# A decoder layer on one core: a new order of steps, one transposed tile of maxima, both value halves in one bank

### What does this kernel compute?

```python
x = x + latent_attention(layernorm(x))          # causal, one head, 32 wide, 4 small products
x = x + xattn(layernorm(x), ctx, ctx, mask)     # 32 query heads in 8 groups, head size 8, causal
x = x + moe(layernorm(x))                       # 32 experts, top 8 cut at a cumulated 0.8

def xattn(Q, K, V, attention_mask, w_q, w_k, w_v, w_o, b_o):
    G, HG, HD = 8, 4, 8
    q = (Q @ w_q.T).reshape(B, S, G, HG, HD)
    k = (K @ w_k.T).reshape(B, S, G, HD)
    v = (V @ w_v.T).reshape(B, S, G, HD)
    scores = jnp.einsum('bnghd,bmgd->bnghm', q, k) / jnp.sqrt(HD)
    scores = jnp.where(attention_mask == 0, -inf, scores)
    scores = jnp.where(causal, scores, -inf)
    attn = jax.nn.softmax(scores, axis=-1)
    out = jnp.einsum('bnghm,bmgd->bnghd', attn, v).reshape(B, S, D)
    return out @ w_o.T + b_o
```

### What does the change do?

1. `AT`, the order of every engine's list, is laid out anew. Among TensorE's steps, kT now stands right after mx2 instead of after mx5, and oT, r8, r9 and r17b stand at other places between the maxima.
2. mx0 to mx2 wait for the first half of the queries, mx3 to mx5 for the second, where mx0 waited for both.
3. The maxima lie in one 128x128 tile `NM` (four blocks of 32 columns) instead of four tiles. Step c makes one transpose instead of four. ScalarE's copy out of it is now four copies of 256 elements instead of one of 1024, and s0 starts after two of them, s2 after all four.
4. The two halves of the value product gather in one PSUM bank: each weight slice is 32 columns, with zeros where the other half's groups lie (`va`, `vaL`, of 2 x 144 columns, `vaL` no longer inside `PT`). There is one copy out (128x512) instead of two, four transposes back instead of eight, one reciprocal and one multiplication instead of two each. The columns of `o_nat` come out in another order, and the rows of `w_o` are put in that order on the host.

```diff
@@ -19,6 +19,7 @@
 KEEP = 0.8
 H = 64
 VW = 66
+VP = P + 16
 NTOK = NB * P
 SLOTS = NTOK // P
 NFULL = NTOK * SENT // P
@@ -45,29 +46,28 @@
 C1 = 3 * P + 4 * DC + NG
 C2 = P + NE + NE + NFULL + SLOTS + NE + 4 + TOP + NB + 1
 
-PERIOD = 18.74
+PERIOD = 18.81
 AT = {
-    "PE": {"r4": -3.9, "r6": 0.5, "r7": 3.5, "kv": 5.8, "r8": 6.8, "r9": 7.9, "r11": 9.9, "r12": 11.9, "kT": 12.6, "r13": 15.3,
-           "wqs": 16, "r15": 18.5, "r16": 20.4, "r17": 23.7, "r17b": 25.7, "mx0": 27.1, "mx1": 27.7, "mx2": 28.4, "mx3": 29.2, "mx4": 30.1, "mx5": 31,
-           "c": 32.9, "s0": 34.5, "s1": 35.6, "s2": 36.1, "s3": 36.6, "s4": 37.1, "s5": 37.6, "pv0": 38.6, "pv1": 41.3,
-           "vt0": 42.9, "vt1": 44.9, "oT": 48, "wo": 50.8, "xT": 56.9, "lg": 59.3, "T0": 60.5 + (NB - 1) * PERIOD, "T1": 61 + (NB - 1) * PERIOD, "rk": 62.9, "la1": 74.5 + (SEEN - 1) * PERIOD,
-           "la2": 80 + (SEEN - 1) * PERIOD, "la3": 86.2 + (SEEN - 1) * PERIOD},
-    "ACT": {"mk": -7, "r7": 5.7, "kv": 6.3, "r8": 7.3, "r10": 8.2, "r11": 9.3, "r12": 12, "kT": 12.5, "r15": 18.9, "r16": 21.4,
-           "r17": 24.6, "r17b": 26.4, "c": 33.8, "s0": 34.9, "s1": 36.4, "s2": 37, "s3": 37.6, "s4": 38.1, "s5": 39.4, "pv0": 40, "pv1": 41.8,
-           "oT": 47.9, "xT": 57.8, "g1": 60.1, "xt0": 60.5 + (NB - 1) * PERIOD, "xt1": 61 + (NB - 1) * PERIOD},
-    "DVE": {"r1": -17.3, "mi": -9.85, "r4": -3.1, "r5": -1.1, "r6": 1.1, "r7": 4.8, "mk": 6, "kv": 7.6, "r9": 8.6, "r10": 14.1, "r13": 16.1,
-           "wqc": 17, "r16": 22.2, "mx0": 27.9, "mx1": 28.6, "mx2": 29.3, "mx3": 30.2, "mx4": 31, "mx5": 31.8,
-            "vt0": 43.5, "vt1": 45.4, "wo": 51.8, "n3": 55.7, "g1": 58.7, "g2": 60.6, "g3": 61.3, "g4": 61.5, "g5": 61.8, "g6": 62.1,
-           "po": 62.9, "g7": 64, "g8": 73.7, "g9": 74.2, "g10": 75.2, "g11": 75.4, "g12": 75.6, "g13": 75.8, "la1": 77.4 + (SEEN - 1) * PERIOD,
-           "la2": 83 + (SEEN - 1) * PERIOD, "la3": 86.5 + (SEEN - 1) * PERIOD},
-    "POOL": {"r1": -12, "r4": -2.2, "r7": 3.9, "r13": 17.4, "kL": 29.5, "r17": 46.3, "wo": 51.5, "xT": 60, "sc0": 74.6, "sc1": 77.4, "sc2": 80.5,
-           "sc3": 82.6, "sc4": 84.5, "sc5": 86.4, "sc6": 87.7},
-    "SP": {"ldx": -6.0, "ldc": -2.0, "n3": 42.5, **{f"w{n}": 25.0 + 12.0 * n for n in range(10)}}}
+    "PE": {"r4": -5.91, "r6": -1.46, "r7": -0.51, "kv": 3.16, "r8": 4.61, "r9": 6.02, "kT": 8.89, "r11": 8.94, "r12": 10.8, "r13": 13.12,
+           "wqs": 13.68, "r15": 15.01, "r16": 16.98, "r17": 20.32, "mx0": 23.55, "r17b": 24.03, "mx1": 25.07, "mx2": 27.6, "mx3": 28.39,
+           "mx4": 29.47, "mx5": 29.72, "c": 31.72, "s0": 32.59, "s1": 33.46, "s2": 33.52, "s3": 34, "s4": 34.2, "s5": 35.41, "pv0": 36.43,
+           "pv1": 37.02, "vt": 42.14, "oT": 44.01, "wo": 50.41, "xT": 54.23, "lg": 54.95, "rk": 60.6, "la1": 320.4, "la2": 324.37, "la3": 327.58,
+           "T0": 341.19, "T1": 351.47},
+    "ACT": {"mk": -7.48, "r7": 4.01, "kv": 4.56, "r8": 6.69, "r10": 7.27, "r11": 8.91, "kT": 10.22, "r12": 10.46, "r15": 14.71, "r16": 19.85,
+           "r17": 22.99, "r17b": 25.6, "c": 30.89, "s0": 31.29, "s1": 31.9, "s2": 33.65, "s3": 34.08, "s4": 34.96, "s5": 38.4, "pv1": 38.77,
+           "oT": 46.22, "xT": 57.11, "g1": 57.29, "xt0": 346.55, "xt1": 347.22},
+    "DVE": {"r1": -19.84, "mi": -17.36, "mk": -10.38, "r4": -3.58, "r5": -1.67, "r6": -0.12, "r7": 1.74, "kv": 4.67, "r9": 4.69, "r10": 14.48,
+           "r13": 15.93, "wqc": 16.63, "r16": 19.59, "mx0": 23.69, "mx1": 24.85, "mx2": 25.91, "mx3": 28.65, "mx4": 29.77, "mx5": 31.1, "vt": 41.67,
+           "wo": 51.81, "n3": 54.59, "g1": 55.99, "g2": 56.51, "g3": 57.19, "g4": 57.78, "g5": 59.91, "po": 60.41, "g6": 61.12, "g7": 68.87,
+           "g8": 71.35, "g9": 71.63, "g10": 71.85, "g11": 72.47, "g12": 73.41, "g13": 74.65, "la1": 323.38, "la2": 324.33, "la3": 327.24},
+    "POOL": {"r1": -17.68, "r4": -3.42, "r7": -1.4, "r13": 15.66, "kL": 17.28, "r17": 45.27, "wo": 50.73, "xT": 52.46, "sc0": 73.38, "sc1": 73.69,
+           "sc2": 73.96, "sc3": 76.16, "sc4": 76.2, "sc5": 76.66, "sc6": 82.43},
+    "SP": {"ldx": -25.94, "ldc": -21.07, "n3": 35.45, **{f"w{n}": 25.0 + 12.0 * n for n in range(10)}}}
 ONCE = {"mi", "mk", "wqs", "wqc", "la1", "la2", "la3", "T0", "T1", "xt0", "xt1"} | {f"w{n}" for n in range(10)}
 ORDER = {e: [(s, b) for _, s, b in sorted((at + PERIOD * b, s, b) for s, at in steps.items() for b in range(NB) if s not in ONCE or b == 0)] for e, steps in AT.items()}
 
-READ = {"kv": ("klo", 1), "kT": ("KA", 1), **{f"mx{u}": ("rmax", u + 1) for u in range(6)}, "c": ("Q3c", 1),
-        **{f"s{i}": ("e", i + 1) for i in range(6)}, **{f"vt{n}": ("on", n + 1) for n in range(2)},
+READ = {"kv": ("klo", 1), "kT": ("KA", 1), **{f"mx{u}": ("rmax", u + 1) for u in range(6)}, "c": ("Q3c", 2),
+        **{f"s{i}": ("e", i + 1) for i in range(6)}, "vt": ("on", 1),
         "oT": ("oT2_sb", 1), "wo": ("x2", 1), "xT": ("xT_sb", 1), "lg": ("eall", 1), "rk": ("pt", 1),
         "la1": ("grp", 2), "la2": ("cums", 1), "la3": ("lists", 2)}
 USES = [(s, b) for s, b in ORDER["PE"] if s in READ]
@@ -149,12 +149,12 @@
         kN3 = [k[:, :, 0:CR].rearrange("p f (t c) -> p f t c", t=3) for k in kN]
         KA_all = sb("KA", [P, 2 * NG * P], f32r)
         KA = [KA_all[:, p * NG * P:(p + 1) * NG * P].rearrange("p (g m) -> p g m", g=NG) for p in range(2)]
-        va = two("va", [P, NG * (HD + 1) + 32])
-        va_g = [v[:, 0:NG * (HD + 1)].rearrange("p (g d) -> p g d", g=NG) for v in va]
-        NM = sb("NM", [P, HG, P])
+        va, vaL = two("va", [P, 2 * VP]), two("vaL", [P, 2 * VP])
+        va_g = [v[:, :].rearrange("p (n w) -> p n w", n=2)[:, :, 0:P].rearrange("p n (k c) -> p n k c", c=32) for v in va]
+        vaL_g = [v[:, :].rearrange("p (n w) -> p n w", n=2)[:, :, 0:P].rearrange("p n (i k c) -> p n i k c", k=2, c=32) for v in vaL]
+        NM = sb("NM", [P, 4, 32])
         PT = sb("PT", [P, NG, HG, P])
         KL = sb("KL", [P, NG * H], f32r)
-        vaL = [PT[:, 6, 2 * p:2 * p + 2, :].rearrange("p h n -> p (h n)") for p in range(2)]
         VC = sb("VC", [P, 2, HG, P])
         rdx = two("rdx", [P, NG * HG])
 
...
         names = ("wsum w_tok w_first w_kv w_small w_more w_con wgu wd mcol setup_v setup_g setup_p folded zw "
                  "cen mv1 xeps c mvc rsc chat chatT chT qkv rc rsn qk v_sb qkT qkT_sb "
...
@@ -352,13 +352,14 @@
             pool.wait_ge(S["mv1"], 1)
             gp.tensor_scalar(xeps[0][:, :], mv["ln1"][0][:, 1:2], EPS, EPS, ALU.add, ALU.mult).then_inc(S["xeps"], 1)
             for p in range(2):
-                gp.memset(va[p][:, NG * (HD + 1):], 0.0).then_inc(S["setup_g"], 1)
+                gp.memset(va[p][:, :], 0.0).then_inc(S["setup_g"], 1)
                 gp.memset(vaL[p][:, :], 0.0).then_inc(S["vl"], 1)
                 pool.wait_ge(S["vl"], 3 * p + 1)
-                for u in range(2):
-                    gp.memset(vaL[p][u * H:u * H + H, :].rearrange("p (n c) -> p n c", c=H)[:, :, 32 * u + HD:32 * u + HD + 1], 1.0).then_inc(S["vl"], 1)
-                    pool.wait_ge(S["vl"], 3 * p + 2 + u)
-                gp.memset(va_g[p][:, :, HD:HD + 1], 1.0).then_inc(S["setup_g"], 1)
+                for k in range(2):
+                    gp.memset(vaL_g[p][k * H:k * H + H, :, :, k, HD:HD + 1], 1.0).then_inc(S["vl"], 1)
+                    pool.wait_ge(S["vl"], 3 * p + 2 + k)
+                pool.wait_ge(S["setup_g"], 12 + 4 * p)
+                gp.memset(va_g[p][:, :, :, HD:HD + 1], 1.0).then_inc(S["setup_g"], 1)
                 gp.memset(ev[p][:, NE:], -5.0).then_inc(S["setup_g"], 1)
                 gp.memset(rowb[p][:, ROW:], 0.0).then_inc(S["setup_g"], 1)
             gp.memset(e7[:, SENT:], -5.0).then_inc(S["setup_g"], 1)
@@ -511,12 +512,12 @@
                     act.wait_ge(S["setup_g"], 19)
                 if b >= 2:
                     act.wait_ge(S["pv"], nth("pv", b - 2, 2))
-                copy(va_g[b % 2][:, :, 0:HD], o[:, GD:2 * GD].rearrange("p (g d) -> p g d", g=NG))
+                copy(va_g[b % 2][:, :, :, 0:HD], o[:, GD:2 * GD].rearrange("p (n k d) -> p n k d", n=2, k=4))
                 if b == 0:
                     act.wait_ge(S["vl"], 6)
-                for u in range(2):
-                    last = copy(vaL[b % 2][u * H:u * H + H, :].rearrange("p (n c) -> p n c", c=H)[:, :, 32 * u:32 * u + HD],
-                                o[0:H, GD:2 * GD].rearrange("p (n two d) -> p n two d", two=2, d=HD)[:, :, u, :])
+                for k in range(2):
+                    last = copy(vaL_g[b % 2][k * H:k * H + H, :, :, k, 0:HD],
+                                o[0:H, GD:2 * GD].rearrange("p (n i k d) -> p n i k d", n=2, k=2, d=HD)[:, :, :, k, :])
                 last.then_inc(S["va"], 1)
 
             def kT(b):
@@ -531,7 +532,12 @@
 
             def c(b):
                 act.wait_ge(S["cT"], nth("cT", b))
-                copy(Q2[b % 2][CR:MR, :, :, :, :].rearrange("p f a h n -> p f (a h n)"), ring_bank("c", b)[CR:MR, :].unsqueeze(1).to_broadcast([MR - CR, 2, HG * P])).then_inc(S["Q3c"], 1)
```

(94 more changed lines are left out.)

### What does the profiler show before the change?

One profiled execution on the slowest core, in us unless ns is written; L12 is line 12 of the kernel. 1 busy time (PEld: TensorE's weight loads), 2 busy tenths in 40 slices (PEclk: granted clock), 3 DMA queues, 4 the chain that ended last, 5 costly groups with the idle time before them and its releaser, 6 DMA issues.

```text
span 587.1 us, 13730 instructions
## 1 busy us (share of the span) xinstructions
PE 510.1 (87%) x3369; PEld 409.8 (70%) x3369; DVE 386.6 (66%) x1890; ACT 335.6 (57%) x837; POOL 337.1 (57%) x492
## 2 busy tenths in 40 slices
PE   4789999999999999999876998999999989997850
PEld 2667777777777777777554766887888877776640
DVE  4446887777787777777656554354555548777885
ACT  3467767776767777776432444455565555554430
POOL 4112276666767666676666777465666656564660
PEclk9989999999999999999975999899999999999995
DMA  6422338722221222211114788676546688987854
GB/s 207 134 83 55 126 122 252 188 91 92 93 92 76 82 92 81 103 58 71 76 75 137 236 268 265 193 216 198 170 114 191 188 275 276 319 242 240 272 190 166
DMA packets 52318, 94.04 MB, mean 160 GB/s; under 512 B 10023, under 2 KB 41423, under 8 KB 52051
## 3 DMA queue, kind: packets, MB, share of 16 engines
q1 hardware_dynamic: 36050, 44.70, 26.9%
q0 software_dynamic: 12288, 32.15, 14.6%
q10 hardware_dynamic: 3904, 16.31, 8.8%
HBM read 53.76 MB, written 43.54 MB: 166 GB/s over the span
## 4 chain that ended last, share of the span: by engine, by line
PE 53%; ACT 11%; DMA 10%; SPq 8%; DVE 8%; issue 7%; POOL 2%; POOLq 0%; DVEq 0%; ACTq 0%
PE bank L1311 10%; DMA pool_a<-rows 7%; ACT KA L529 5%; PE bank L1337 5%; PE bank L1163 4%; PE bank L1170 4%; PE bank L1015 4%; SPq L322 4%; PE bank L1262 3%; PE bank L1135 3%; ACT Q L452 3%; PE bank L1185 3%; SPq L323 3%; PE bank L1190 2%; PE bank L1010 2%
## 5 line engine op out<-in xcount | busy, mean ns | idle before, releaser
L441 POOL DMA_INDIRECT parts<-PT,dst_all x108 | 109.5, 1014 | 69.3 <-ACT PT L452 43.5
L431 POOL DMA_INDIRECT rows<-rowb,idx x112 | 110.8, 989 | 50.4 <-DVE rowb L828 24.1
L1311 PE MATMUL bank<-wgu_sb,PT 128*128 x576 | 128.4, 347 | 7.0 <-issue 5.8
L1311 PEld LDWEIGHTS bank<-wgu_sb,PT 128*128 128x128 f32 x576 | 91.5, 192 | 25.5 <-issue 23.8
L452 ACT ACTIVATE PT<-bank 128x512 f32<-128x512 f32 (+1 forms) x158 | 77.2, 513 | 52.9 <-PE bank L1337 31.2
L950 DVE SCALAR_TENSOR_TENSOR PT<-PT,bank 128x192 f32<-128x192 f32 x72 | 25.5, 354 | 85.1 <-ACT PT L581 84.9
L1337 PE MATMUL bank<-wd_sb,VC 96*128 x288 | 76.1, 386 | 1.3 <-ACT VC L452 1.3
L452 ACT ACTIVATE VC<-bank 96x256 f32<-96x256 f32 (+1 forms) x104 | 46.4, 446 | 38.2 <-PE bank L1327 21.8
L541 ACT ACTIVATE PT<-bank 128x512 f32<-128x512 f32 x96 | 52.6, 600 | 16.4 <-PE bank L1170 16.3
L1337 PEld LDWEIGHTS bank<-wd_sb,VC 96*128 96x128 f32 x288 | 51.9, 191 | 8.0 <-issue 3.3
L1262 PE MATMUL bank<-con,pool_a 128*128 128x128 f32 x288 | 45.5, 281 | 10.8 <-DMA pool_a<-rows 10.5
(11 more groups left out here) (256 smaller groups left out, 1146.3 us busy)
## 6 DMA issues: line engine op xcount, KB each, us to landing
pool_a<-rows SPq DMA_DIRECT2D x144, 148.5 KB
wgu_sb<-wgu_d SPq DMA_DIRECT2D x8, 768.0 KB, 5.3
pool_a<-parts ACTq DMA_DIRECT2D x5, 896.0 KB
KA<-parts ACTq DMA_DIRECT2D x5, 896.0 KB, 7.4
Q<-parts ACTq DMA_DIRECT2D x4, 896.0 KB, 5.6
rows<-pad SPq DMA_DIRECT2D x23, 152.0 KB, 1.9
wd_sb<-wd_d SPq DMA_DIRECT2D x2, 1536.0 KB, 10.5
pool_a<-x_d SPq DMA_DIRECT2D x16, 128.0 KB, 2.0
```

What stands on the lines that cost most here:

```text
L431: gp.indirect_dma_start(out=rows, out_offset=bass.IndirectOffsetOnAxis(ap=idx[b % 2][:, k:k + 1], axis=0), in_=rowb[b % 2][:, :], in_offse ...
L441: gp.indirect_dma_start(out=parts, out_offset=bass.IndirectOffsetOnAxis(ap=dst[q % NDST][:, j:j + 1], axis=0), in_=yb[q % FEED][:, j, :], ...
L1311: last = t.matmul(GU_PS[q % 2][:, j * 2 * NI:(j + 1) * 2 * NI], xTb[q % 2][:, j, k * P:(k + 1) * P], wgu_sb[:, k, one_of(expert[i]), :].sq ...
```

### How long did it take before?

| | |
|---|---|
| median of 3 runs | 590.12 us (589.41 to 594.02) |
| profiled execution, its own time | 588.87 us |
| span of its trace | 587.1 us |
| TensorE busy | 510.1 us (87%), 3369 matmuls |
| VectorE busy | 386.6 us (66%) |
| ScalarE busy | 335.6 us (57%) |
| GpSimd busy | 337.1 us (57%) |
| chain that ended last | PE 53%, ACT 11%, DMA 10%, SP's queue 8%, DVE 8%, issue 7%, POOL 2% |
| 117 to 200 us | TensorE busy 78.1 of 83 us, granted clock 1.00 |
| 298 to 340 us | TensorE busy 32.3 of 42 us, granted clock 0.80 |

### What happened to the run time?

Faster: a run takes 1.5% less time than it did.

The kernel takes 582.15 us (577.61 to 584.64, 10 runs) against 590.02 us (588.96 to 594.02, 10 runs) before: 0.985 of the time, 95% interval 0.982 to 0.988, 7.9 us less. TensorE is busy 495.9 us instead of 510.1, with 3257 matmuls instead of 3369: 112 fewer, seven for each of 16 batches.

A forecast was written before the change was run, and what follows sets the result against it. PE's work (about 16.3 of 17.2 us a period) was taken as the bound; 0.8 to 1.1 us less over 14 or 15 periods gives 11 to 16 us, a microsecond given back: 590.1 - 13 = 577 us, 8 in 10 between 570 and 586.

The forecast's parts named there:

- TensorE's saved work: Per batch, three transposes of the maxima and four transposes back fewer on PE: 0.8 us less.
- I take the waits as about equal, 0 to 0.3 better: PE's waits for ScalarE and VectorE, about 0.9 us a period, stay about equal or shrink by up to 0.3 us.
- VectorE's six maxima: Way to be slower: PE waits for VectorE's maxima, 1.5 us more a period, about 600 us; slower had chance 0.05.
- the ring bank held by the KA copies: Same slower case: PE waits for eight KA copies holding a ring bank, 1.5 us more a period, about 600 us.
- the path of the maxima's copy: ScalarE's eight KA copies (1.80 us and more), right before the copy of the maxima, should be over by then.
- the first scores: In each batch's attention they need only half of the copies, so start some 0.25 us sooner.
- bound a period by their busy time: ScalarE's and VectorE's busy time doesn't bound a period; their savings and costs count only through PE's waits.
- The forecast microsecond from the second half: The unchanged second half just starts earlier, giving a microsecond or so back in the hand-over, which hangs on scatters.

The follow-up runs named there:

- the last two variants: Changed kernel with seven transposes a batch put back, 579.71 us; changed kernel with the first batch's eight KA copies behind oT_sb, 579.3 us.

### Why was the prediction right about the direction and the range, and too high in the gain?

The prediction was 577 us, 570 to 586, faster by over 1%. The measured 582.15 us lies in the range and the direction is right; the gain is 7.9 us where 13 were forecast.

**Main cause of the gain.** The period of the first half fell from 17.27 to 16.65 us over 15 periods. Seven fewer transposes a batch, one copy fewer and one wide division instead of two narrow ones do that by themselves: with the new operations in the old order of steps the kernel had a period of 16.49 us and took 579.9 us, and TensorE's busy time in a period fell from 16.2 to 15.6 us while its idle time stayed at 1.0. The new order added nothing to the result: 582.2 us against 579.9, with intervals that overlap.

**TensorE's saved work, sized about right, but in the new order not what bounds the period.** The prediction put it at 0.8 us a period. In the old order the mean period fell by 0.78 us, but that is partly luck: the kernel before had a fall of the clock in its first period, and the middle one of the fifteen fell by 0.67, from 17.22 to 16.55. In the new order the saving lies in a wait: with the seven transposes a batch put back into the changed kernel, it took 579.7 us and kept a period of 16.43 us. The period there is that of something else.

**The step that failed: "I take the waits as about equal, 0 to 0.3 better".** TensorE's waits went from 0.9 to 1.8 us in a typical period, from 1.1 to 1.6 over all 16. The prediction looked for the danger at VectorE's six maxima and at the ring bank held by the KA copies. Neither cost anything: the wait ahead of the transpose of the maxima went to 2.0 us in all 16 batches where it had been 4.4, and that behind it from 12.5 to 8.6 us. The new wait, 14.3 us, stood in two lists whose order the prediction had not followed. GpSimd's bias addition moved from between its fourth and fifth scatter to behind the seventh, and VectorE's statistics of the next x moved from behind to ahead of the step that lets the scatters start. Together with the load of x (2.0 us) that closes a ring of waits of 16.7 us that no TensorE instruction is part of. With the bias addition alone moved ahead of the last three scatters, the kernel took 572.2 us (564.8 to 574.7) with a period of 15.72; with the statistics also moved behind the step, 565.3 us and 15.26. So the new order holds 17 us more than it gave, behind two numbers in its table. A part of it the prediction had not counted at all: with both moves TensorE's busy time in a period is 14.9 us instead of the 15.6 of the same work in the old order.

**The parts that were expected and came.** The KA copies did leave the path of the maxima's copy, and the first scores did start sooner. ScalarE and VectorE did not bound a period by their busy time. The forecast microsecond from the second half can't be told: the experts' first transposes start 6.9 us earlier and the median is 7.9 us lower, but in the profiled executions the stretch behind them took 277.5 us where it was 273.4.

**The start, which the prediction left out.** The first transpose of the maxima comes at 35.2 us instead of 32.3, a loss of 2.9 us, a third of the gain of the periods (9.3 us). Four products that took 1.08 us at 22.6 us of the kernel before take 2.04 us at 23.6 us of the changed one; TensorE's durations halve near 31 us instead of near 21. Moving the first batch's eight KA copies behind the attention's copy brought the transpose to 34.6 us and left those products at 2.05 us, so the copies are a small part. With the old order it comes at 32.2 us, so the loss lies in the order of steps. Which steps of the first two batches do it wasn't tried further and stays open.

### What carries over to other kernels?

When a change reorders static lists on several engines, follow each moved step that another engine waits for, on the slow engines too: a 0.7 us addition placed behind seven 1 us scatters closed the ring that set the period, in a kernel whose TensorE was 85% busy. Look for a ring: start at a step, go to what it waits for, and see whether you come back to it one batch later; its length is a floor for the period, and work taken off an engine outside it is free but worth nothing. Rings can lie close together, and then opening the first shows only the distance to the next (0.9 us a period here, and 0.5 more for the second). Time the new work in the old order as well, since it tells the two parts of such a change apart in one run. And look at the single distances between batches before trusting their mean: one fall of the clock in the first of fifteen made a saving of 0.67 us look like 0.78.

### What did the runs show of the hardware?

The new wait had a second price. In the windows of the changed kernel, from 82 us on (the columns are the stretch, its length, busy time and instructions of PE, PEld, DVE, ACT and POOL, the granted clock, the DMA share and GB/s), TensorE is busy 2.24 of 4 us where the wait lies, and in the next 4 us the granted clock is 0.63:

```profile
82.00:86.00 4.00, 2.24 (x12) 1.93 (x13) 2.73 (x16) 2.17 (x5) 2.42 (x7) 0.95 0.11 43
86.00:90.00 4.00, 4.00 (x19) 3.60 (x18) 1.64 (x9) 2.92 (x6) 1.59 (x3) 0.63 0.83 204
90.00:94.00 4.00, 4.00 (x54) 2.92 (x54) 2.95 (x16) 2.32 (x8) 2.25 (x5) 1.00 0.47 171
```

In the 3 us from 137 us the granted clock is 0.50, the lower of the two levels, 1.2 GHz instead of 2.4, and near 206 us it falls again to 0.59. That is three of the fifteen periods, each right behind the wait for x1, and each of these periods lasts 18.0 to 18.4 us instead of 16.7 (82.49 to 100.68 us from one s0 to the next): some 1.5 us each. It did not come with every such wait. The kernels with the first KA copies late and with the statistics of x behind g13 alone have one such fall each, near 219 and 217 us; that with the transposes put back, where the wait is 0.4 to 0.9 us instead of 1.27, has none up to 280 us. In the variant with both moves the granted clock is 1.00 from 40 to 277 us. The Trainium skill, "TensorE: Matmul & The Clock Gate", Part 1, gives TensorE's clock the same two levels and lets it follow how busy the engine has been; by that, the trace agrees.

How much of the spread this makes is only partly known. Over the twelve executions of the changed kernel on record the time follows the mean granted clock: the four fastest (577.6 to 580.3 us) have 0.963 to 0.966, the four slowest (583.4 to 586.2 us) 0.953 to 0.961. But only one of them has a trace. Its three falls in the first half make some 4.5 us, about as much as it lies above the median, and its second half has more falls and is 4 us longer than that of the kernel before, so the two can't be told apart. A wider spread isn't the mark of the new wait either: the changed kernel's ten runs span 577.6 to 584.6 us, and the seven runs of the kernel before beside the last two variants 586.6 to 593.7.

GpSimd was held 0.96 to 1.19 us by each scatter of 128 rows (0.97 in the middle), with 0.30 us between two, so seven take about 9 us of a 16.7 us period before any wait. The Trainium skill, "DMA: Bandwidth & Descriptors", SWDGE vs HWDGE vs iDMA, says that for a DMA issued from GpSimd a core of that engine computes the descriptors in software; the trace agrees in that the engine is busy for the whole 1 us; what it does in it the trace doesn't show.

Splitting ScalarE's copy of the maxima from one of 9x1024 (1.02 us) into four of 9x256 made it 1.54 us in all; the first two, which s0 needs, are done 0.8 us after the transpose. The split by itself did not shorten TensorE's wait: with the new work in the old order, where the eight KA copies (2.17 us) still stand ahead of it, that wait is 13.3 us in 16 batches, against 12.5 before the change. It fell to 8.6 us only with the new order, in which the KA copies are done by then.
